# Stacking the second attention layer's queries by 128-row products instead of 64-row halves

## The chip, the cores and the metric

The program runs on all eight cores of one Trainium2 chip, in two dies: cores 0 to 3 and cores 4 to 7. Every core works alone on one eighth of the tokens, and no data pass between cores. The metric is the device time of one execution, in microseconds, of the slowest core. The engines named below are PE (TensorE's products; PEld is its weight loads), DVE (VectorE), ACT (ScalarE), POOL (GpSimd) and SP (SyncE, which issues DMAs).

## What is computed

Two blocks in sequence, each a gated cross-attention and a gated feed-forward part, on `x` of shape (4, 512, 256) with a context of the same shape and 16 heads of 16 features. The first block has rotary embeddings and a binarised feed-forward part, the second a pair mask and a mixture of eight experts. Only the second attention matters here:

```
query  = layernorm(x) @ W_q + b_q          # 16 heads of 16 features
key_   = ctx @ W_k + b_k
scores = einsum('bhqd,bhkd->bhqk', query, key_) / sqrt(16)
attn   = softmax(where(mask == 0, -1e9, scores))
x      = x + tanh(g_xattn[1]) * (attn @ value) @ W_o ...
```

A core holds 256 queries (two tiles of 128) and 512 keys of one batch entry.

## The kernel before

**Order.** One list of steps, `ORDER` (lines 84 to 109), is walked by every engine; each engine issues its own part of a step and waits on semaphores for the others. There is no scheduler. A step's first number is the layer: `QS.1.0.0` is layer 1 (the second attention), feature tile 0, half 0. Results of PE pass through eight banks of PSUM, and a region is written again only when its reader has drained it.

**High and low parts.** Queries and keys are split into a high part (`q_hi`, `k_hi`) and the remainder (`q_lo`, `k_lo`), both of the 32-bit type that PE multiplies in one pass. A score product of one head then contracts over a stack of 64 rows, four slots of 16: high and low parts set beside each other so that one product gives all the terms needed. Slot 3 takes the negated row maxima.

**Stacking.** `QH.l.ft` makes `q_hi` on ACT (line 832 in layer 1) and then `q_lo` on DVE (line 1068), 128 features by 256 queries. `QS.l.ft.half` (`stack_queries`, lines 476 to 485) puts the features of four heads into their stacks by products with 0/1 selection matrices `sel`. It has four products of 256 columns, high and low for each of two heads' pairs `i`. The selection matrix of a pair `i` is 128 by 128, and only its rows 32i to 32i+31 hold ones, since it is filled from the identity (lines 789 to 793) over a zeroed tile (line 1229). The products take rows 0 to 63 for half 0 and rows 64 to 127 for half 1. ACT, or DVE for `QS.1.0.1`, then copies the result to `q_op` (lines 849 and 1083). `KS` does the same for the keys with products of 32 rows (line 473).

**What follows.** `MAX.l.b.i.t` (line 513) is one head's scores for a tile of 128 queries, a product over 64 rows and 512 columns, used only for the row maximum that DVE takes (line 1101, 32 per layer). Even heads lie on rows 0 to 63 of `q_op` and `k_op`, odd ones on rows 64 to 127. `SC` (line 538) are the scores for the softmax, `PV` (line 557) the weighted values, `v` (line 497) the value projection. `WD` (line 688) is a product of a zero tile of 128 rows with 512 columns; nothing reads it.

**Places of the change.** `QS.1` stands in three places of the list:

```
kp.1.1.1 qp.1.0 QH.1.0 KH.1.1 WD.14 qp.1.1 QS.1.0.0 QS.1.0.1 QH.1.1 KS.1.1.0 MAX.1.0.0.0 QP.1.1 MAX.1.0.1.0
MAX.1.0.2.0 WD.38 MAX.1.0.3.0 BV.1 QS.1.1.0 WD.37 MAX.1.0.2.1
MAX.1.1.1.0 QS.1.1.1 MAX.1.1.0.1
```

Of the kernel before, what the change touches and what calls it, by code (L numbers as in the profile page):

```python
# [31 lines left out]
P = 128  # L32
# [6 lines left out]
STACK = 4 * HD  # L39
# [126 lines left out]
def bass_flamingo(nc, d, out):  # L166
    ctx = ExitStack()
    with ctx:
# [108 lines left out]
        def filled(ins, key):  # L277
            ins.then_inc(region_full[uses[key][0]], 1)
# [132 lines left out]
        def _(pe):  # L411
            def before(key):

                region, n = uses[key]
                if n:
                    pe.wait_ge(region_free[region], n)
                return VIEW[region]
# [58 lines left out]
            def stack_queries(l, ft, half):  # L476
                key = ("QS", l, ft, half)
                o = before(key).rearrange("p (h n) -> p h n", h=2)
                pe.wait_ge(qlo_ok, 2 * l + ft + 1)
                mine = slice(STACK * half, STACK * (half + 1))  # L480
                for j in range(2):
                    i = 2 * half + j
                    pe.matmul(o[:, j, :], sel[mine, QHI, i, :], q_hi[mine, :], start=True, stop=False)
                    mm = pe.matmul(o[:, j, :], sel[mine, QLO, i, :], q_lo[mine, :], start=False, stop=True)
                filled(mm, key)
# [198 lines left out]
            for e in plan:  # L684
# [12 lines left out]
                elif kind == "KS":  # L697
                    if e == ("KS", 0, 0, 0):
                        pe.wait_ge(sel_ok, 1)
                    stack_keys(*a)  # L700
                elif kind == "QS":
                    stack_queries(*a)
                elif kind == "v":
                    value_rows(*a)
# [18 lines left out]
                elif kind == "E":  # L723
                    l, b = a
                    wait_free(pe, ("O", l, b))
                    transposed(e, [o_heads[:, b % 2, t * P:(t + 1) * P] for t in range(QT)])
                elif kind == "OF":
                    l, ft = a
# [701 lines left out]
```

## Time and profile before

| | us |
|---|---|
| three runs | 170.46, 171.27, 173.14 (median 171.27) |
| the profiled execution | 169.83 |
| its span on the slowest core, core 3 | 168.1 |
| spans of the other seven cores | 161.3 to 164.4 |
| granted clock of PE, core 3 and core 1 | 0.949 and 0.979 (the other six 1.000) |

A granted clock of 1.00 is 2.4 GHz and one of 0.50 is 1.2 GHz; a mean between them says for what share of the time the core was at either. The spans of cores at 1.000 differ by 1.1 us. The times of all runs are those of the slowest core, so a single core that falls behind sets the result.

On the slowest core PE is busy for 161.0 us (96% of the span), DVE for 109.0 us, ACT for 95.3 us and POOL for 69.5 us. PE's figure is one of modelled ends and includes the products of the zero tile, so it says that PE is seldom without an instruction, not that it computes at its peak. The chain of work that ended last is 88% PE.

### The profile page before, as it was taken

What the parts mean: (1) busy time and instruction counts of PE and PEld (TensorE: products, weight loads), DVE (VectorE), ACT (ScalarE), POOL (GpSimd) and SP (SyncE); (2) the same over time, 40 slices, a digit from 0 to 9 for tenths busy, and PEclk for the clock granted to TensorE, in tenths of its full rate; (3) what the DMA queues carried; (4) which work ended last, traced back from release to release, by engine and by line L of the source; (5) the groups of instructions that cost most, each with busy time, mean ns of one, the idle gap of its engine ahead of it and who ended that gap; (6) DMA issues with size and microseconds to landing.
All of it is one profiled execution on the core that took longest, in us unless ns stands there. A gap on an engine that the chain in (4) does not pass through costs nothing.

```text
span 168.1 us, 3082 instructions; the slowest of 8 cores (161.3 to 168.1 us)
## 1 busy us (share of the span) xinstructions
PE 161.0 (96%) x1080; PEld 101.0 (60%) x1080; DVE 109.0 (65%) x275; ACT 95.3 (57%) x144; POOL 69.5 (41%) x67
## 2 busy tenths in 40 slices
PE   6999989999999999999999999999979889999996
PEld 2546436554444467887635543344435579999993
DVE  1426999979853047757386366898993435499573
ACT  3553576996898627803452055466975245966660
POOL 5130013589859936305900005910025290799000
PEclk9999999999999999999985555999999999999999
DMA  5899800903257001000000070000291000000001
GB/s 140 203 219 239 288 17 10 289 22 126 66 194 253 0 16 47 4 0 2 2 0 0 2 225 29 2 2 0 66 391 50 0 4 0 6 0 0 0 4 62
DMA packets 9263, 12.51 MB, mean 74 GB/s; under 512 B 768, under 2 KB 5760, under 8 KB 9248
## 3 DMA queue, kind: packets, MB, share of 16 engines
q1 hardware_dynamic: 8640, 11.83, 22.9%
q10 hardware_dynamic: 608, 0.49, 1.0%
q8 instruction: 9, 0.15, 0.3%
q14 instruction: 6, 0.05, 0.1%
HBM read 11.99 MB, written 0.26 MB: 73 GB/s over the span
## 4 chain that ended last, share of the span: by engine, by line
PE 88%; DVE 4%; issue 4%; ACT 2%; POOL 1%; DVEq 0%; ACTq 0%; POOLq 0%
PE ps L557 10%; PE ps L513 9%; PE ps L635 8%; PE ps L645 8%; PE ps L688 7%; PE ps L538 7%; PE ps L497 5%; PE ps L430 4%; PE ps L679 3%; PE ps L532 3%; PE ps L578 2%; PE ps L565 2%; PE ps L473 2%; PE ps L446 2%; PE ps L743 2%
## 5 line engine op out<-in xcount | busy, mean ns | idle before, releaser
L1101 DVE CUSTOM_DVE_ANT_0 junk<-ps,m_add_q 128x512 bf16<-128x512 f32 x32 | 20.8, 689 | 7.2 <-PE ps L513 6.7
L513 PE MATMUL ps<-k_op,q_op 64*128 64x512 f32 x64 | 23.1, 521 | 0.5 <-DVE max_q L1101 0.4
L1101 DVE CUSTOM_DVE_ANT_0 junk<-ps,m_key 128x512 bf16<-128x512 f32 x32 | 20.6, 687 | 2.4 <-PE ps L513 2.0
L1256 POOL TENSOR_SCALAR units_late<-stage 128x1024 fp32r<-128x1024 f32 x6 | 6.7, 1125 | 34.0 <-DMA stage<-in_units 34.0
L557 PE MATMUL ps<-probs,values 128*17 128x256 f32 x256 | 18.3, 383 | 0.2
L885 ACT ACTIVATE probs<-ps,key_bias 128x1024 f32<-128x1024 f32 x16 | 17.2, 1113 | 0.7 <-PE ps L538 0.6
L538 PE MATMUL ps<-q_op,k_op 64*128 64x256 f32 x128 | 15.7, 326 | 0.8 <-DVE probs L1110 0.8
L538 PEld LDWEIGHTS ps<-q_op,k_op 64*128 64x128 f32 x128 | 10.7, 195 | 9.7 <-issue 7.5
L513 PEld LDWEIGHTS ps<-k_op,q_op 64*128 64x128 f32 x64 | 9.7, 207 | 10.8 <-issue 6.8
L688 PE MATMUL ps<-idle 128*128 128x512 bf16 x48 | 15.5, 392 | 0.2 <-DVE q_lo L1068 0.2
L1258 POOL TENSOR_TENSOR units_late<-stage,units_late 128x1024 fp32r<-128x1024 f32 x6 | 15.0, 2494 | 0.5
L1197 DVE TENSOR_TENSOR hid<-sq,hid 128x512 fp32r<-128x512 f32 x10 | 9.8, 975 | 7.0 <-ACT hid L968 6.8
L885 ACT ACTIVATE probs<-ps 128x1024 f32<-128x1024 f32 x8 | 8.2, 1024 | 7.3 <-PE ps L538 7.3
L1209 DVE SCALAR_TENSOR_TENSOR x_tok<-ps,gate,x_tok 128x256 f32<-128x256 f32 x20 | 8.7, 477 | 2.7 <-PE ps L645 2.4
L873 ACT ACTIVATE probs<-probs 128x1024 f32<-128x1024 f32 x8 | 8.4, 1058 | 2.8 <-DVE probs L1110 2.7
L497 PE MATMUL ps<-w_att,ctx_t 128*128 128x256 f32 x32 | 10.0, 448 | 0.0
L1282 POOL TENSOR_TENSOR rstd<-var_e,minus_half 128x2 f32<-128x2 f32 x4 | 3.0, 744 | 17.0 <-DVE var_e L994 17.0
L557 PEld LDWEIGHTS ps<-probs,values 128*17 128x17 f32 x256 | 5.1, 96 | 7.7 <-issue 3.3
L1258 POOL TENSOR_TENSOR units_early<-stage,units_early 128x1024 fp32r<-128x1024 f32 x4 | 9.5, 2363 | 0.3
L1110 DVE TENSOR_TENSOR probs<-ps,m_add_k 128x1024 f32<-128x1024 f32 x8 | 9.3, 1217 | 0.2 <-issue 0.2
L1122 DVE RECIPROCAL rec<-ps 128x8 f32<-128x8 f32 x8 | 1.6, 205 | 11.1 <-PE ps L565 11.0
L1338 POOL TENSOR_TENSOR w_size<-stage 128x1024 f32<-128x1024 f32 (+1 forms) x2 | 3.1, 1544 | 12.7 <-ACT stage L929 12.6
(172 smaller groups left out, 343.0 us busy)
## 6 DMA issues: line engine op xcount, KB each, us to landing
stage<-in_units SPq DMA_DIRECT2D x5, 1024.0 KB, 5.4
stage<-in_w1T SPq DMA_DIRECT2D x1, 1024.0 KB, 13.4
stage<-in_w2T SPq DMA_DIRECT2D x1, 1024.0 KB, 15.3
ctx_t<-in_ctxT SPq DMA_DIRECT2D x2, 256.0 KB, 6.1
w_att<-in_l_wv SPq DMA_DIRECT2D x2, 256.0 KB, 5.7
w_att<-in_l_wo SPq DMA_DIRECT2D x2, 256.0 KB, 8.6
stage<-in_mask_q SPq DMA_DIRECT2D x1, 512.0 KB, 3.6
stage<-in_mask_k SPq DMA_DIRECT2D x1, 512.0 KB, 5.9
```

Source lines behind the costliest of these rows:

```text
L497: mm = pe.matmul(view(key)[:, j * D:(j + 1) * D], ctx_t[:, c, t * P:(t + 1) * P], w_att[:, W["v"], c, :], start=(c == 0), stop=(c == CT - 1))
L513: filled(pe.matmul(o, q_op[half, g, t * P:(t + 1) * P], k_op[half, key_group(l, g), :], start=True, stop=True), key)
L538: mm = pe.matmul(o[:, a, (i // 2) * Q:(i // 2 + 1) * Q], k_op[half, key_group(l, g), kt * P:(kt + 1) * P], q_op[half, g, :], start=alone, ...
L557: mm = pe.matmul(o[32 * i:32 * i + VW, :], values[:, l, kt, IN_BATCH * b + i, :], probs[:, s % PROB_SLOTS, i % 2, i // 2, :], start=(kt == ...
L635: mm = pe.matmul(o[:, 0, f * Q:(f + 1) * Q], unit(e)[:, a, 0, c * EF + f * P:c * EF + (f + 1) * P], (xT_hi, xT_lo)[b][:, c, :], start=(f = ...
L645: mm = pe.matmul(unit_rows(e, t), hid1[:, b, e % 2, f, t * P:(t + 1) * P], unit(e)[:, a, 1, f * D:(f + 1) * D], start=(f == 0 and j == 0), ...
L688: pe.matmul(before(e), idle[:, :], idle[:, :].unsqueeze(1).to_broadcast([P, S // P, P]), start=True, stop=True)
L885: drained(act.activation(o, view(e), ACT.Exp, scale=SCALE, **bias), e)
L1101: drained(dve.tensor_tensor_reduce(junk[:, len(maxima) % 2, :], view(e), mask, 1.0, LOWEST, ALU.add, ALU.max, max_q[:, l, col:col + 1]), e)
L1110: drained(dve.tensor_tensor(o, view(e).rearrange("p b (h n) -> p (b h) n", h=2), m_add_k[:, kt, :].unsqueeze(1).to_broadcast([P, IN_BATCH, ...
L1197: dve.tensor_tensor(hid1[:, 1, n % 2, :, :], sq1[:, n % 2, :, :], hid1[:, 0, n % 2, :, :].bitcast(F32), ALU.subtract).then_inc(h1_ok, 1)
L1258: pool.tensor_tensor(unit(e)[:, 1], src, unit(e)[:, 0].bitcast(F32), ALU.subtract).then_inc(unit_ok, 1)
```

## The change

The products of `QS` in layer 1 contract over all 128 rows. The added 64 rows of the selection matrix are zeros, so the sums are the same. Layer 0 is as it was. No instruction is added, removed or moved on any engine, and the semaphores are the same.

```diff
@@ -477,7 +477,7 @@
                 key = ("QS", l, ft, half)
                 o = before(key).rearrange("p (h n) -> p h n", h=2)
                 pe.wait_ge(qlo_ok, 2 * l + ft + 1)
-                mine = slice(STACK * half, STACK * (half + 1))
+                mine = slice(0, P) if l else slice(STACK * half, STACK * (half + 1))
                 for j in range(2):
                     i = 2 * half + j
                     pe.matmul(o[:, j, :], sel[mine, QHI, i, :], q_hi[mine, :], start=True, stop=False)
```

## Rows read from the trace of the kernel before

**Rows 1.** Cores: span, mean granted clock.
```profile
core 0: 162.4 us, clock 1.000
core 1: 164.4 us, clock 0.979
...
core 3: 168.1 us, clock 0.949
...
core 5: 161.3 us, clock 1.000
```

**Rows 2.** Stretches of core 3: us, PE, PEld, DVE, ACT, POOL busy, PEclk, DMA.
```profile
84.00:86.00 2.00, 1.83 (x9) 0.65 (x7) 1.53 (x3) 1.70 (x3) 0.00 (x1) 1.00 0.00 0
86.00:88.00 2.00, 2.00 (x7) 0.76 (x6) 1.96 (x8) 0.57 (x1) 0.00 (x0) 0.80 0.00 0
...
104.00:128.00 24.00, 22.80 (x227) 10.54 (x226) 21.38 (x49) 16.10 (x21) 8.53 (x5) 0.99 0.25 89
```

**Rows 3.** The same view of core 5.
```profile
84.00:86.00 2.00, 1.83 (x9) 0.61 (x7) 1.53 (x3) 1.66 (x3) 0.00 (x0) 1.00 0.00 0
```

**Rows 4.** The same view of core 1.
```profile
88.00:90.00 2.00, 2.00 (x8) 1.13 (x7) 1.47 (x5) 0.96 (x2) 0.00 (x0) 0.51 0.00 0
...
94.00:96.00 2.00, 2.00 (x9) 1.45 (x9) 1.28 (x4) 0.27 (x1) 0.00 (x0) 0.78 0.01 2
```

**Rows 5.** Chain of waits, core 5: start, us, what.
```profile
84.62 0.50 DVE q_lo L1068
...
88.38 0.12 PE ps L484
```

**Rows 6.** PE in order of time, core 5, first place: start, us, what.
```profile
82.88 0.48 PE L483 MATMUL ps<-q_hi,sel 64*128 64x256 f32 x2 [0.15 <-DVEq L1070]
83.08 0.28 PE L484 MATMUL ps<-q_lo,sel 64*128 64x256 f32 x1
...
83.44 0.28 PE L484 MATMUL ps<-q_lo,sel 64*128 64x256 f32 x1
...
84.44 0.56 PE L513 MATMUL ps<-k_op,q_op 64*128 64x512 f32 x2
```

**Rows 7.** The same view, core 5, second place.
```profile
87.25 0.49 PE L513 MATMUL ps<-k_op,q_op 64*128 64x512 f32 x1
87.67 0.39 PE L688 MATMUL ps<-idle 128*128 128x512 bf16 x1
87.99 0.49 PE L513 MATMUL ps<-k_op,q_op 64*128 64x512 f32 x1
88.00 0.39 PE L483 MATMUL ps<-q_hi,sel 64*128 64x256 f32 x1
...
88.45 0.28 PE L484 MATMUL ps<-q_lo,sel 64*128 64x256 f32 x1
88.66 0.39 PE L688 MATMUL ps<-idle 128*128 128x512 bf16 x1
```

**Rows 8.** The same view, core 5, third place.
```profile
92.27 0.50 PE L513 MATMUL ps<-k_op,q_op 64*128 64x512 f32 x1
92.60 0.28 PE L483 MATMUL ps<-q_hi,sel 64*128 64x256 f32 x1
92.72 0.28 PE L484 MATMUL ps<-q_lo,sel 64*128 64x256 f32 x1
...
93.19 0.49 PE L513 MATMUL ps<-k_op,q_op 64*128 64x512 f32 x1
```

**Rows 9.** DVE in order of time, core 5, around the first and third place.
```profile
83.75 0.69 DVE L1083 CAST q_op<-ps 128x512 fp32r<-128x512 f32 x1 [0.17 <-PE ps L484]
...
85.40 0.69 DVE L1101 CUSTOM_DVE_ANT_0 junk<-ps,m_add_q 128x512 bf16<-128x512 f32 x1 [0.29 <-DVE q_lo L1068]
...
93.72 0.69 DVE L1101 CUSTOM_DVE_ANT_0 junk<-ps,m_add_q 128x512 bf16<-128x512 f32 x1
```

**Rows 10.** PE in order of time, core 5: 128-row products of the experts.
```profile
130.35 1.07 PE L635 MATMUL ps<-xT_hi,units_early 128*128 128x256 f32 x8
```

## The prediction, made before the changed kernel ran

> **What bounds the kernel.** I read the cores first. The profiled execution took 169.83 us, and its slowest core, core 3, spans 168.1 us; 1.7 us lie around the span. The three timed runs have a median of 171.27 us, 1.4 us above this execution, which I keep in mind as spread and not as a term. Six cores have a granted clock of 1.000 and spans near 161 to 162 us; core 1 has 0.979 and 164.4 us, core 3 has 0.949 and 168.1 us [rows 1]. The program is the same on all. So the time reported is the time of a core whose TensorE clock fell to 1.2 GHz, and the ordinary work would end some 6 us earlier.
>
> Next, the busy time by stretches. On core 3 the clock is 1.00 from 84 to 86 us, 0.80 from 86 to 88 us, and from 104 us on the mean is 0.99 again [rows 2]. A mean of 0.80 over 2 us is 0.8 us at half clock, so it fell near 87.2 us. A mean of 0.99 over the 24 us from 104 allows at most another half a microsecond of it. That is about 17 us at 1.2 GHz, for a span 6.8 us longer than core 5's: 0.40 us lost for each one at the lower level, because other engines set part of the pace. Core 1 has 0.51 from 88 to 90 us and 0.78 from 94 to 96 us [rows 4]: it fell at about 88 us, was back before 95 us, and lost 2 to 3 us. Both fell at the same place of the program, four or five microseconds behind the first `QS.1` [rows 6].
>
> What had PE done there? From 83.4 to 88 us it ran products of 32 rows (`KS`), products of 64 rows (`MAX`), a few zero products, and short waits [rows 6, 7]. Ahead of that, and behind it from the value projection on, it runs 128-row products. Core 5, which kept its clock, shows the same 1.83 us busy of 2.00 from 84 to 86 us as core 3, which lost it [rows 2, 3]. Busy time does not tell the two apart, so it hangs on something that the cores do not share and that this trace does not show.
>
> For the instructions themselves I take core 5, which is undisturbed. The chain of waits runs there through `q_lo` at 84.62 us and through the second place's stacking products at 88.38 us [rows 5], so what is added in those places lengthens the core's time.
>
> **The change, part by part.** Sixteen products take 128 rows for 64. No DMA, wait, or instruction of another engine differs.
>
> *One product.* Four 64-row products on the same rows start 0.12 us apart (92.60, 92.72) [rows 8]. Eight 128-row products of 256 columns and of the same kind take 1.07 us including the last one's tail of some 0.28 us, 0.11 us apart [rows 10]. A product with twice the rows costs the same; what is lost is that it can no longer run beside one on the other rows.
>
> *First place, QS.1.0.0 with QS.1.0.1.* Now the two halves run side by side: eight products from 82.88 to the last start at 83.44 us [rows 6]. In sequence the second starts 0.20 us behind the first (83.08, as now) and the other six 0.117 us apart, the last at 83.78 us, 0.34 us later. Half 0 comes first in the list and is ready at the same time as before. Half 1 is waited for by DVE, which copies it at 83.75 us for 0.69 us [rows 9]: now from 84.09 to 84.78 us. ACT makes the next `q_hi` after it, but is busy until 84.1 us anyway, which hides most of the delay there. DVE's `q_lo` stood at 84.62 us and goes to 84.78, and with it all that follows: +0.16 us. The keys' products and the first two `MAX` products behind them move by up to 0.34 us; those two, 84.44 to 85.00 us [rows 6], then end at 85.34, still ahead of DVE's first maximum at 85.40 + 0.16 [rows 9]. That 0.2 us is their whole cover: were it gone, +0.34 would pass. Below: nothing, if half 1 were as early as today. I take 0.16.
>
> *Second place, QS.1.1.0.* A `MAX` product on rows 64 to 127 starts at 87.99 and the first stacking product, on rows 0 to 63, at 88.00 us: side by side [rows 7]. With 128 rows it waits for `MAX`. The nearest row for that is 87.25 to 87.67, a `MAX` product followed by one of 128 rows: 0.42 us. Then 0.45 us for the four (88.00 to 88.45) and 0.12 us to the zero product, which no longer changes the shape. That is 0.99 us from `MAX` to the zero product, against 0.67 (87.99 to 88.66): +0.32 us on the chain. The lower bound is zero again, if the chip packed it as now; the upper one 0.45, if none of the group ran under the `MAX` product.
>
> *Third place, QS.1.1.1.* It lies on rows 64 to 127, as the `MAX` before it, so nothing ran side by side. Its shape now differs from both neighbours: 0.42 for 0.33 us ahead (92.27 to 92.60 [rows 8]), and 0.1 us more for the first product's weights, as in the other places. The next `MAX`, 93.19 us, moves by 0.2. DVE takes it at 93.72 us, when it is ready to within some hundredths [rows 9]; PE itself is then held by DVE's maxima and has the room. I count 0.05 us, between 0 and 0.20.
>
> *Sum on an undisturbed core:* 0.16 + 0.32 + 0.05 = **0.53 us**, between 0 and 0.99 (0.34 + 0.45 + 0.20).
>
> The Trainium skill, "TensorEngine Tiling (Array Packing)", section "Theoretical Speedup", speaks against the change: contractions of 64 rows or fewer may run up to twice as fast when two share the array. By that, the pair in the first place would lose 4 x 0.117 = 0.47 us instead of the 0.34 that the rows show, and the sum would be nearer 0.66; the trace shows less than a doubling.
>
> *The clock.* The change puts eight full-height products, and 0.34 us more of them, directly before the stretch in which the clock fell, and four at its far end at 88 us, where core 1 and core 3 were already low. Whether fuller products beside a sparse stretch keep the clock up, or bring it back earlier, no row shows. The bounds are those of the cores [rows 1]: from no gain to the whole difference between core 3 and the cores at 1.000. I take the whole difference as likelier than any single other value, because the falls stand exactly between the two edited places and because six of eight cores passed there anyway, so that a little may do.
>
> The Trainium skill, "TensorE: Matmul & The Clock Gate", Part 1, says that the gate follows how busy the engine has been lately. By busy time alone this change adds a third of a microsecond, which is rival 1 with hardly any gain. On core 3 and core 5 the trace shows equal busy time with different clocks.
>
> **The forecast and its rivals.**
> *Forecast: no core falls in the typical run.* The slowest core is then like core 0 or 7, 162.4 us [rows 1], + 0.53 + 1.7 = **164.7 us**, own range 164.1 to 165.5. Chance 0.42.
> *Rival 1: the clock falls as before.* For it: all four executions known are far above 164 us, eight cores give eight occasions, and one is enough. The stretch of 64-row and 32-row products between the edited places is untouched. Then 169.83 + 0.53 = 170.4 for an execution like the profiled one and 171.27 + 0.53 = 171.8 at the median; range 170.4 to 173.7. Chance 0.40.
> *Rival 2: it falls, but is back sooner,* as on core 1, because the two later places now carry full rows: 164.4 + 0.53 + 1.7 = 166.7 us, up to 168.2 if it takes some 10 us. For it: core 1 shows that form. Against it: core 3 with the same work took 17 us. Chance 0.10, of which 0.08 below 167.8.
> *Rival 3: slower.* The delays move the sparse stretch later and the serial groups open the waits of the `MAX` stage, and a fallen core stays at 1.2 GHz into the score stage. At 0.40 us lost per us, 174.7 (2% above 171.27) is reached when 10.0 us are lost above 164.7, that is with 25 us at the low level, from 87 to past 112 us; 28 us would give 176. Against it: both fallen cores were back by 105 us, and the added products fill the array. Chance 0.08.
> *The change does nothing,* if the chip still ran the 128-row products under their neighbours: the sum is 0, which lies in the ranges above.
>
> **How the numbers follow.** The predicted time is the forecast's, 164.7 us. Repeats of this kernel differ by more than 1%, so a change of 2%, 3.4 us, is about what can be told from none. Faster by over 2%, below 167.8 us: 0.42 + 0.08 = 0.50. Within 2%: 0.40 + 0.02 = 0.42. Slower: 0.08. Since forecast and first rival hold nearly equal chances 7 us apart, the range has to span both: 164.0 to 172.8 us leaves out rival 3, the upper end of rival 1 and a little below the forecast.
>
> **What would show it.** The clock: all cores at 1.000 for the forecast; a core at 0.95 with 0.50 behind 87 us for rival 1; a short one, near 0.98, for rival 2. First place: the eight products one after another, the last some 0.3 us later than now against the first, and `q_lo` about 0.16 us later. Second place: 0.99 us from `MAX` to the zero product. On undisturbed cores the span grows by half a microsecond; if it shrinks or grows by more than one, the sum is wrong. A fall in another place of the program would make the argument on the clock wrong whatever the time.

## The result and the profile after

The changed kernel takes **164.56 us** (median of four runs, 164.12 to 164.88) where the kernel before takes 171.22 us (170.46 to 173.14). The ratio is 0.962, with an interval of 0.958 to 0.967; ratios leave out executions that stand out as disturbed. The forecast was 164.7 us.

The cores of the changed kernel's profiled execution; its time is 164.56 us, so 1.8 us lie around the longest span:

```profile
core 0: 162.7 us, clock 1.000
core 1: 162.6 us, clock 1.000
...
core 3: 162.6 us, clock 1.000
...
core 5: 162.2 us, clock 1.000
...
core 7: 162.8 us, clock 1.000
```

Against [rows 1], core 3 went from 168.1 to 162.6 us and core 1 from 164.4 to 162.6 us, while core 0 and core 5, which had kept their clock before, are 0.3 and 0.9 us longer. The gain is all in the clock, and the instructions themselves cost something. In the page's 40 equal slices, the granted clock of the slowest core, in tenths, has no low place left; the first line is the kernel before, the second the changed one:

```profile
PEclk9999999999999999999985555999999999999999
PEclk9999999999999999999999999999999999999999
```

Core 5 by stretches, to be read against [rows 2, 3]; the columns are the same:

```profile
84.00:86.00 2.00, 2.00 (x12) 0.97 (x10) 1.28 (x3) 1.87 (x3) 0.33 (x1) 1.00 0.00 0
86.00:88.00 2.00, 2.00 (x8) 0.84 (x7) 2.00 (x7) 0.45 (x2) 0.00 (x0) 1.00 0.00 0
```

PE is at 2.00 of 2.00 from 84 to 86 us instead of 1.83. The clock stays at 1.00, that is 2.4 GHz, as it does here on all eight cores.

PE in order of time on core 5, first and second place, against [rows 6, 7]:

```profile
83.24 0.36 PE L483 MATMUL ps<-q_hi,sel 128*128 128x256 f32 x1 [0.15 <-DVEq L1070]
83.43 0.28 PE L484 MATMUL ps<-q_lo,sel 128*128 128x256 f32 x1
...
84.12 0.28 PE L484 MATMUL ps<-q_lo,sel 128*128 128x256 f32 x1
...
84.98 0.69 PE L513 MATMUL ps<-k_op,q_op 64*128 64x512 f32 x2
...
88.40 0.50 PE L513 MATMUL ps<-k_op,q_op 64*128 64x512 f32 x1
88.83 0.39 PE L483 MATMUL ps<-q_hi,sel 128*128 128x256 f32 x1
...
89.29 0.28 PE L484 MATMUL ps<-q_lo,sel 128*128 128x256 f32 x1
89.41 0.39 PE L688 MATMUL ps<-idle 128*128 128x512 bf16 x1
```

This execution came to the first place 0.36 us later than the one before did, so all that follows is counted from the first stacking product (83.24 and 82.88 us). The last of the eight starts 0.88 us behind the first, against 0.56: 0.32 us more, and nothing side by side any longer. In the second place the first stacking product stands 0.43 us behind `MAX` instead of beside it, and the zero product 1.01 us behind `MAX`, against 0.67.

DVE in order of time on core 5, against [rows 9]:

```profile
84.43 0.69 DVE L1083 CAST q_op<-ps 128x512 fp32r<-128x512 f32 x1 [0.50 <-PE ps L484]
85.04 0.48 DVE L1068 SCALAR_TENSOR_TENSOR q_lo<-ps,consts,q_hi 128x256 fp32r<-128x256 f32 x1
85.80 0.69 DVE L1101 CUSTOM_DVE_ANT_0 junk<-ps,m_add_q 128x512 bf16<-128x512 f32 x1 [0.29 <-DVE q_lo L1068]
...
94.44 0.69 DVE L1101 CUSTOM_DVE_ANT_0 junk<-ps,m_add_q 128x512 bf16<-128x512 f32 x1 [0.16 <-PE ps L513]
```

The copy of half 1 starts 0.32 us later against the first product (1.19 for 0.87 us), but `q_lo` behind it only 0.06 us later (1.80 for 1.74), and the first maximum 0.04 us.

### The profile page after: what moved, and what is told of

It reads as the page before. It is cut to its first block, busy times and chain, and to the rows that moved or that the text cites. A ratio compares the mean times of both kernels' runs of the same rounds, so it can differ in the third digit from the quotient of the medians.

```text
span 162.8 us, 3082 instructions; the slowest of 8 cores (161.9 to 162.8 us)
## 1 busy us (share of the span) xinstructions
PE 155.9 (96%) x1080; PEld 99.0 (61%) x1080; DVE 108.5 (67%) x275; ACT 95.5 (59%) x144; POOL 69.4 (43%) x67
## 4 chain that ended last, share of the span: by engine, by line
PE 89%; DVE 4%; issue 4%; ACT 2%; POOL 1%; DVEq 0%; POOLq 0%
PE ps L557 11%; PE ps L513 9%; PE ps L635 9%; PE ps L645 8%; PE ps L688 7%; PE ps L538 7%; PE ps L430 5%; PE ps L497 4%; PE ps L679 4%; PE ps L473 2%; PE ps L578 2%; PE ps L565 2%; PE ps L532 2%; PE ps L446 2%; PE ps L743 2%
## 5 line engine op out<-in xcount | busy, mean ns | idle before, releaser
L513 PE MATMUL ps<-k_op,q_op 64*128 64x512 f32 x64 | 20.5, 468 | 0.5 <-DVE max_q L1101 0.4
L538 PE MATMUL ps<-q_op,k_op 64*128 64x256 f32 x128 | 15.0, 314 | 0.8 <-DVE probs L1110 0.8
L538 PEld LDWEIGHTS ps<-q_op,k_op 64*128 64x128 f32 x128 | 10.2, 184 | 8.5 <-issue 6.3
L513 PEld LDWEIGHTS ps<-k_op,q_op 64*128 64x128 f32 x64 | 8.9, 183 | 9.6 <-issue 5.0
L968 ACT CAST hid<-sq 128x512 fp32r<-128x512 f32 x10 | 6.2, 622 | 3.6 <-PE ps L645 3.5
```

Source lines behind the costliest of these rows:

```text
L513: filled(pe.matmul(o, q_op[half, g, t * P:(t + 1) * P], k_op[half, key_group(l, g), :], start=True, stop=True), key)
L538: mm = pe.matmul(o[:, a, (i // 2) * Q:(i // 2 + 1) * Q], k_op[half, key_group(l, g), kt * P:(kt + 1) * P], q_op[half, g, :], start=alone, ...
```

## The experiments

The question was which part of the edit keeps the clock, and by what: the rows, the longer work, or the shift of what follows. Every execution lists span and granted clock of each core, so besides the times I count core executions (one core in one execution) whose mean clock was below 1.000. The table counts every execution; it is the measure on which the readings below rest. A mean does not say where in the program the clock fell; only the one profiled execution of each run does. Cores at 1.000 are called undisturbed.

| kernel | executions | cores below 1.000 | executions with none | median us |
|---|---|---|---|---|
| before, beside the others (three chips) | 36 | 133 of 288 | 0 | 170.1 to 170.4 |
| changed | 16 | 8 of 128 | 11 | 164.56, 165.27, 166.03 |
| first place only | 16 | 22 of 128 | 1 | 170.92, 166.16, 166.79 |
| second and third place only | 10 | 36 of 80 | 0 | 170.50 |
| 64 rows, half 1 issued twice | 4 | 1 of 32 | 3 | 165.12 |
| 64 rows, one zero product more | 4 | 0 of 32 | 4 | 165.64 |
| 64 rows, PE idle instead | 4 | 6 of 32 | 1 | 169.36 |
| changed, one zero product less | 5 | 24 of 40 | 0 | 170.98 |
| half 1 alone at 128 rows | 4 | 3 of 32 | 1 | 168.14 |
| first place, more zero products at the start | 6 | 5 of 48 | 1 | 166.68 |

### The first place alone

```diff
-                mine = slice(0, P) if l else slice(STACK * half, STACK * (half + 1))
+                mine = slice(0, P) if l and ft == 0 else slice(STACK * half, STACK * (half + 1))
```

> Layer 1's first place alone (QS.1.0.0 and QS.1.0.1) at 128 rows, the second and third at 64 as before. Theory A, the full-height products directly ahead of the sparse stretch keep the clock: all eight cores at 1.000 and 164.2 to 164.5 us, below the changed kernel by the 0.3 us that its second place costs. Theory B, the later places matter (they bring a fallen clock back, or keep it): some core at 0.95 to 0.98 again and 168 to 172 us.

Measured: 170.92 us (166.65 to 171.35). By time this is a miss, and by theory B's words it would have been taken for the loss of the clock at 87 us. The trace says otherwise. Core 1 of this execution, 169.6 us long at a mean clock of 0.960, by stretches:

```profile
10.00:12.00 2.00, 2.00 (x4) 0.37 (x2) 0.00 (x0) 0.70 (x3) 1.56 (x5) 0.69 0.96 191
12.00:24.00 12.00, 12.00 (x24) 6.77 (x24) 3.55 (x7) 3.46 (x7) 0.01 (x1) 0.50 0.69 203
...
90.00:104.00 14.00, 13.73 (x64) 7.59 (x63) 11.61 (x33) 7.20 (x11) 2.21 (x1) 1.00 0.08 23
```

The clock is at half between about 11 and 24 us. This core is late from then on and reaches the first place only at 91.12 us; over the stretch behind it, 90 to 104 us, the clock is whole. What stands before this early fall, PE in order of time on the same core:

```profile
5.59 0.38 PE L688 MATMUL ps<-idle 128*128 128x512 bf16 x1
8.46 1.16 PE L750 MATMUL ps<-consts 128*128 128x128 f32 x8 [2.49 <-DMA consts<-in_consts]
```

PE waited 2.49 us for the load of the constants. This part of the program is the same in all kernels here. So there is a second place at which the clock can fall, and the edit does not touch it. In this profiled execution no core fell behind the first place.

### The first place alone, twice more, beside the changed kernel

> The first place alone at 128 rows once more, in more executions, because the last ones were held up in another part: in the profiled one core 1 waited 2.49 us for the constants and its clock fell near 10.8 us, while no core fell near 87 us. Theory A (the first place keeps the clock at 87 us; the early fall comes from a late load and belongs to no edit): most executions at 164.2 to 164.6 us with all cores at 1.000, none with a core at 0.949 or 0.979; any slow one has its fall before 25 us. Theory B (this form brings the early fall itself): again most executions at 166 to 171 us with one core at 0.96.

> The changed kernel beside the first place alone on one chip. Theory A: 164.5 us, 0.2 to 0.35 us above the first place alone where both have all cores at 1.000, and early falls about as often as there. Theory B: no early falls here, 164.5 us, against 166 to 171 us for the first place alone.

> The first place alone at 128 rows a third time, as the control of the last on the same chip. Without early falls 164.3 us; with them 166 us. If its 11 fallen cores of 80 were chance against 2 of 80 in the changed kernel, the two come closer here; if they belong to this form, again about 6 of 48.

> The changed kernel a third time, on the same chip as the last two. 164.5 to 165.3 us, cores at 1.000 spanning 0.35 to 0.45 us more than those of the first place alone. Theory A: 2 to 6 early falls of 48, as many as in the control. Theory B: at most 2.

Measured: the first place alone 166.16 us (164.43 to 166.64) and 166.79 us (165.20 to 188.70); the changed kernel on the same chips 165.27 us (164.82 to 166.35) and 166.03 us (164.57 to 171.23). In the three profiled executions of the first place alone five cores fell, at 10.8, 10.8, 11.4, 21.3 and 22.6 us, and none later; in the three of the changed kernel none fell. So the first place alone does hold the clock at 87 us wherever a trace was taken.

The falls near 22 us have a neighbour that is worth seeing. Core 5 of the profiled execution in the last experiment below, PE in order of time and by stretches:

```profile
19.27 0.49 PE L473 MATMUL ps<-k_hi,sel 32*128 32x512 f32 x2
19.93 0.40 PE L483 MATMUL ps<-q_hi,sel 64*128 64x256 f32 x2
...
21.43 1.04 PE L513 MATMUL ps<-k_op,q_op 64*128 64x512 f32 x3
```

```profile
22.00:24.00 2.00, 2.00 (x3) 0.54 (x3) 1.86 (x6) 2.00 (x2) 0.00 (x0) 0.64 0.00 0
```

This is the first attention's own run of `KS`, `QS` in two 64-row halves side by side, and `MAX`, the same kind of stretch as the one at 87 us, and all kernels here leave it as it was. All four traced falls between 21.3 and 22.6 us stand 3 to 4 us behind its first `KS` product. That full rows there would keep these clocks is not shown; no run tried it.

Of the executions without a trace only clock and span of each core are known, but the two can be read together. In the traces, cores that fell near 87 us ended at 164.4 to 166.5 us for a mean clock of 0.979, at 166.4 and 166.6 us for 0.969 and at 168.1 and 168.6 us for 0.949. Two that fell near 11 us ended at 167.3 us for 0.980 and at 169.6 us for 0.960: a fall at the start cost more for the same time at the low clock. By this, an estimate, two cores of the first place alone look like falls near 87 us, 0.979 with 164.9 us and 0.979 with 164.7 us, though the expectation had said that no core would be at 0.979. In the changed kernel the two cores at 0.950, with 169.3 and 169.5 us in one execution, look like them too. So neither form is shown to be free of the fall near 87 us; it became rare.

Its undisturbed cores span 161.91, 162.09 and 162.03 us on average, those of the changed kernel 162.48 and 162.39 us beside the last two: 0.4 us less, about what was expected. The times were missed: most of the first six were to be at 164.2 to 164.6 us with all cores at 1.000, and one was. This is still no better kernel: its medians are above the changed kernel's each time. It has 22 of 128 cores below 1.000 against 8 of 128. Five of the 22 come from one execution, the one of 188.70 us; without it, the third pair has 6 of 40 against 6 of 48. Nothing before 80 us differs between the two programs, so why more cores lost their clock here stays open, and chance is not excluded.

### The second and third place alone

> The mirror of the last: the second and third place (QS.1.1.0, QS.1.1.1) at 128 rows, the first at 64 as before. Theory A: the clock falls near 87 us as in the kernel before, 169 to 173 us, perhaps a shorter fall since full-height products come at 88 us. Theory B: no fall, 164.5 us.

Measured, as theory A said: 170.50 us (168.15 to 171.29), a ratio of 1.002 (0.999 to 1.006) to the kernel before. 36 of 80 core executions fell, 45% as against 46% of the kernel before. Core 0 of its profiled execution, at 0.949 and 168.6 us:

```profile
86.00:88.00 2.00, 2.00 (x7) 0.76 (x6) 1.98 (x8) 0.53 (x1) 0.00 (x0) 0.79 0.00 0
88.00:90.00 2.00, 2.00 (x6) 1.05 (x6) 1.25 (x3) 0.58 (x1) 0.00 (x0) 0.50 0.00 0
...
104.00:128.00 24.00, 22.82 (x222) 10.45 (x220) 22.24 (x51) 16.43 (x21) 6.97 (x5) 1.00 0.26 89
```

It is the picture of [rows 2]: down near 87 us, back near 104 us. Two more of its cores fell at 87.9 and 88.5 us, and one at 22.4 us. Full rows at 88 us and 93 us neither keep the clock nor bring it back in time to help. They cost about what the changed kernel costs: undisturbed cores span 162.45 us, 0.5 us more than those of the kernel before on the same chip (161.95).

### 64 rows, but half 1 issued twice

```diff
                     mm = pe.matmul(o[:, j, :], sel[mine, QLO, i, :], q_lo[mine, :], start=False, stop=True)
+                    if l and ft == 0 and half == 1:
+                        pe.matmul(o[:, j, :], sel[mine, QHI, i, :], q_hi[mine, :], start=True, stop=False)
+                        mm = pe.matmul(o[:, j, :], sel[mine, QLO, i, :], q_lo[mine, :], start=False, stop=True)
```

> All stacking products at 64 rows as before, but the four of QS.1.0.1 are issued twice (the second time with the same result), so PE works 0.47 us longer there and half 1 is ready later than in the changed kernel (0.47 for 0.34 us), on half the rows. If delay or longer PE work in the first place is what keeps the clock: all at 1.000 and 164.3 to 164.8 us. If the rows are what counts: cores still fall, 169 to 173 us, though perhaps fewer of them, since some 64-row work is added too.

Measured: 165.12 us (164.53 to 166.38), 1 of 32 cores below 1.000. PE in order of time on core 5:

```profile
83.33 0.48 PE L483 MATMUL ps<-q_hi,sel 64*128 64x256 f32 x2 [0.15 <-DVEq L1073]
...
84.36 0.28 PE L487 MATMUL ps<-q_lo,sel 64*128 64x256 f32 x1
```

The last stacking product starts 1.03 us behind the first, where it was 0.56 us in the kernel before, and all are of 64 rows. The clock held, so full rows are not needed. What the changed kernel brings could be its longer work at the first place.

### One zero product more

The list of the kernel before with `WD.50` behind `QS.1.0.1`, which is PE's line 688 once more.

> The kernel before with one zero product of 128 rows by 512 columns (0.21 us) behind QS.1.0.1, which stay at 64 rows. If any full-height product in that place keeps the clock, zero data too: all at 1.000 and 163.9 to 164.5 us, nothing else changed. If it takes the changed kernel's own products: cores fall, 169 to 173 us. In between, fewer fallen cores per run than in the kernel before.

Measured: 165.64 us (165.25 to 165.88), 0 of 32 below 1.000. With it the clock held as well as with the forms before. It does more than was expected of it, though: it needs a free PSUM region, and waits for one. PE on core 5:

```profile
84.38 0.28 PE L484 MATMUL ps<-q_lo,sel 64*128 64x256 f32 x1
85.20 0.39 PE L688 MATMUL ps<-idle 128*128 128x512 bf16 x1 [0.55 <-ACT q_op L849]
85.52 0.50 PE L473 MATMUL ps<-k_hi,sel 32*128 32x512 f32 x2
```

0.55 us of waiting for ACT and then the product move the keys' products by 0.8 us. That goes with the span of its undisturbed cores, 162.78 us, the longest but for the last kernel below, and the median is 1.1 us above the changed kernel's first. The run mixes a shift with added work, so the next one takes the shift alone.

### PE idle instead

```diff
                 key = ("KS", l, ft, half)
+                if (l, ft, half) == (1, 1, 0):
+                    wait_free(pe, ("QS", 1, 0, 0))
                 o = before(key)
```

> The kernel before, all products at 64 rows, but PE waits ahead of the keys' products (KS.1.1.0) until ACT has copied QS.1.0.0: 0.4 to 0.5 us of idle in place of work, with what follows moved by as much. If the shift in time of what follows is what keeps the clock: all cores at 1.000 and 164.2 to 164.8 us. If it takes work of PE: falls as in the kernel before or more, 170 to 173 us.

Measured: 169.36 us (164.65 to 171.33), 6 of 32 below 1.000, in three of four executions. Core 1 of the profiled one, PE in order of time and then by stretches:

```profile
84.48 0.28 PE L486 MATMUL ps<-q_lo,sel 64*128 64x256 f32 x1
85.29 0.50 PE L475 MATMUL ps<-k_hi,sel 32*128 32x512 f32 x2 [0.54 <-ACT q_op L851]
```

```profile
84.00:86.00 2.00, 1.46 (x14) 0.89 (x14) 1.66 (x3) 0.96 (x2) 1.01 (x1) 1.00 0.00 0
86.00:88.00 2.00, 2.00 (x10) 0.92 (x10) 1.64 (x6) 1.11 (x1) 0.00 (x0) 1.00 0.00 0
88.00:90.00 2.00, 2.00 (x8) 0.66 (x5) 1.72 (x6) 1.11 (x1) 0.00 (x0) 0.53 0.00 0
```

PE is idle for 0.54 us, and the clock falls at 88 us as before. The keys' products stand 1.37 us behind the first stacking product (85.29 and 83.92 us), for 0.90 in the kernel before; in the forms that held the clock it was 1.08 (changed), 1.23 (half 1 twice) and 1.70 us (one zero product more). Shift alone does not hold it. Yet 6 of 32 is less than the 15 that the rate of the kernel before would give. The shift has a share in the effect, or four executions are too few; this stays open.

### The changed kernel with one zero product less

The list of the changed kernel without `WD.21`, one of two zero products that stand 2 us behind the first place.

> The changed kernel without one of the two zero products that stand behind the first MAX products (WD.21, 0.22 us of full-height work 2 us behind the first place). If the changed kernel is only just above what keeps the clock: cores fall again in some or all executions, 168 to 172 us. If it has room: all at 1.000 and 164.2 to 164.6 us, up to 0.2 us less than the changed kernel.

Measured: 170.98 us (167.86 to 172.04), 24 of 40 below 1.000, and no execution without. Core 0 and then core 4 of the profiled one:

```profile
86.00:88.00 2.00, 1.86 (x8) 0.72 (x7) 1.83 (x5) 0.57 (x1) 0.00 (x0) 0.94 0.00 0
88.00:90.00 2.00, 2.00 (x5) 0.67 (x3) 1.40 (x6) 1.11 (x1) 0.00 (x0) 0.50 0.00 0
```

```profile
88.00:90.00 2.00, 2.00 (x8) 0.92 (x8) 2.00 (x7) 0.78 (x1) 0.00 (x0) 1.00 0.00 0
90.00:92.00 2.00, 2.00 (x8) 1.23 (x8) 1.08 (x4) 0.80 (x2) 0.00 (x0) 0.57 0.00 0
```

Taking 0.21 us of zero products away gives back nearly the whole gain (170.98 us against 165.27 us of the changed kernel on the same chip), although all sixteen stacking products have 128 rows. Five of the eight cores fell between 87.8 and 90.3 us. The changed kernel is only just on the right side.

This also limits what may be said of the cause. Less the one zero product, this kernel still has some 0.1 us more of PE's work there than the kernel before (0.32 less 0.21), and yet as many cores fell or more: 24 of 40 against 46 of 96 on the same chip. So the added work as a sum does not explain it. When it comes may matter too; no run here separates the two.

### Half 1 alone at 128 rows

> Only QS.1.0.1 at 128 rows; QS.1.0.0 and the later places at 64. Its products then run behind those of QS.1.0.0, as in the changed kernel, with half the added rows. If one group in sequence is enough to keep the clock near 87 us: hardly a core at 0.949 or 0.979, 164.2 to 164.6 us but for early falls. If both halves have to be full: 10 or more of the 32 core executions fall, 168 to 171 us.

Measured: 168.14 us (165.58 to 169.03), 3 of 32 below 1.000. The time lies above the expected one, and again the trace puts the one fall of the profiled execution at the start: core 7, at 10.4 us, behind a wait of 1.18 us for the constants. None fell near 87 us. For the stretch at 87 us, one group run behind the other is enough as far as the one trace shows; the other two fallen cores, 0.98 with 167.2 us and 0.99 with 165.6 us, do not have the clock and span of the traced falls near 87 us either.

### More zero products at the start

The first place alone with `WARM_START` 18 for 14.

> The first place alone at 128 rows, and 18 zero products at the start in place of 14 (0.9 us more of them at 2.4 GHz). In the profiled executions so far the three cores that waited 1.88 us or more for the constants lost their clock near 11 us, and none with a shorter wait. Theory A (early falls come from that wait): they become rare, and the kernel is at 164.3 to 165.2 us with the median below the changed kernel's; the added products may cost up to 0.9 us where the constants come early. Theory B (early falls have another cause): as many as before, 5 or so of 48, 166 us.

Measured: 166.68 us (165.41 to 168.75), 5 of 48 below 1.000, which is what theory B named; the control beside it had 166.79 us and 11 of 48. Nothing was gained, and undisturbed cores span 162.82 us, 0.8 us more than the control's 162.03. Its profiled execution has a fall at 22.6 us on a core that had waited only 0.67 us for the constants. The four traced falls near 11 us stand behind waits of 1.18 to 2.49 us for the constants, but cores with waits of 1.50, 1.52 and 1.60 us kept their clock there. So such a wait does not decide by itself, it does not stand before all early falls, and a longer start is no way to a better kernel. Measured each against the kernel before on its own chip, the changed kernel has ratios of 0.962, 0.970 and 0.969, and the others 0.970 and 0.974 (the first place alone), 0.974 (half 1 twice, one zero product more, and this one) and 0.975 (half 1 alone at 128 rows). None is shown to be better.

## Why the prediction was right, and where its steps were off

**What bounds the kernel: right.** The time is that of a core whose clock fell, in the one traced execution near 87 us. In all 36 further executions of the kernel before, the slowest core had a mean clock of 0.979 or less.

**The clock: right in place and size, and only a judgement in its reason.** The forecast put the effect on full rows beside a sparse stretch, and gave it 0.42 against 0.40 for no effect, with no row that decided between them. That it came true rests in part on luck. The first place does it. The later two do nothing for it (36 of 80 falls with them alone), though the forecast had counted the four products at 88 us in its favour and rival 2 rested on them. Nor do the rows decide: half-height products issued twice and a zero product held the clock too. The forms that held it share that PE is occupied 0.2 to 0.5 us longer between 83 and 86 us, but the changed kernel less one zero product, with some 0.1 us more, lost it as often as the kernel before, so how the added work acts stays open. The step from the trace's sparse stretch to "full rows" was the weak one. Its reading that PE runs 128-row products again from the value projection on was too simple as well: `MAX` products of 64 rows stand among them at 92.27 and 93.19 us [rows 8].

**The sign that would have refuted it.** A fall in another place of the program was to make the argument on the clock wrong. Such falls came, near 11 and 22 us, in six of the profiled executions of other forms, none in the three of the changed kernel. They do not take the effect at 87 us away, but the forecast had counted only one place where a core can lose its clock. The later medians of the changed kernel are 165.27 and 166.03 us, with 8 fallen cores in twelve executions; the second median lies above the forecast's own range of 164.1 to 165.5 us.

**Rival 1, the clock falls as before,** did not come, but it was near: one zero product less brings it back at 170.98 us, inside its range of 170.4 to 173.7. Two of the sixteen executions of the changed kernel took 169.53 and 171.23 us. They have no trace; by clock and span together the second, with two cores at 0.95, looks like falls near 87 us, and the first, with 0.98 at 167.8 us, like an early one. Rival 2 (a shorter fall, 166.7 us) has its time in three others, 166.17 to 166.95 us, with one core at 0.99 each; if the traces of the first place alone are a guide, these were early falls, and not for the reason given. Rival 3 did not show.

**Core time: 0.53 us forecast, 0.4 measured.** From the first stacking product to the first product of the experts (line 635) the median of undisturbed cores in the profiled executions went from 46.00 to 46.38 us. Over all executions their mean span grew by 0.41 us on one chip (162.07 to 162.48) and by 0.27 us on another (162.12 to 162.39). Term by term, on core 5:

*First place, 0.16 forecast, 0.06 measured* (`q_lo`), and the first place alone has the same 0.06 us at the experts (46.06 for 46.00) with spans equal to those of the kernel before. The mis-sized term is DVE's copy: the sum let `q_lo` wait for its end, 0.69 us, whereas DVE starts the next instruction 0.61 us behind the start of one (84.43 to 85.04). That gives 84.70 in place of 84.78 us in the numbers of the forecast. The two `MAX` products moved by 0.18 us and not by 0.34, since the keys' products had stood 0.34 us behind the last stacking product for their own wait, and now stand 0.20 behind it. The cover that the forecast called thin was not used.

*Second place, 0.32 forecast.* The price on PE is right: 1.01 us from `MAX` to the zero product, for 0.99 worked out from [rows 7]. Half of it is absorbed before the third place, whose `MAX` stands 9.56 us behind the first product against 9.39, 0.17 us later. The value projection is where it goes. It started 1.04 us behind the zero product in the kernel before, and now starts 0.83 us behind it; the first two lines are the kernel before, the last two the changed one:

```profile
88.98 0.79 PE L513 MATMUL ps<-k_op,q_op 64*128 64x512 f32 x2
89.70 1.13 PE L497 MATMUL ps<-w_att,ctx_t 128*128 128x256 f32 x4
...
89.73 0.50 PE L513 MATMUL ps<-k_op,q_op 64*128 64x512 f32 x2
90.24 1.13 PE L497 MATMUL ps<-w_att,ctx_t 128*128 128x256 f32 x4
```

The second `MAX` ahead of it used to start 0.29 us behind the first, for DVE to free its region; now the two start together at 89.73 us. The forecast had read this place as PE's own time from the chain.

*Third place, 0.05 forecast, about 0.18 measured.* PE on core 5:

```profile
92.80 0.50 PE L513 MATMUL ps<-k_op,q_op 64*128 64x512 f32 x1
93.23 0.39 PE L483 MATMUL ps<-q_hi,sel 128*128 128x256 f32 x1
...
93.90 0.92 PE L513 MATMUL ps<-k_op,q_op 64*128 64x512 f32 x2
```

From `MAX` over the four to the next `MAX` it is 1.10 us for 0.92, as forecast. But DVE took that `MAX` as soon as it was ready, and so its chain moved in full: 94.44 us is 11.20 behind the first product, for 10.84 before, 0.36 us. The forecast had named DVE's slack there as some hundredths and then counted as if PE's slack were the one that mattered. The errors of the second and third term have opposite signs and nearly cancel.

The rule in the Trainium skill, "TensorEngine Tiling (Array Packing)", "Key Properties", that a change of the tiling mode drains the engine, fits what the third place shows: with the shape changed, the first stacking product stands 0.43 us behind `MAX`, and 0.33 us where both had 64 rows [rows 8]. Such a cost of 0.1 us at the change is what the sum had used. At the group's end the trace shows none: the next `MAX` starts 0.21 us behind the last stacking product (93.69 to 93.90 us), against 0.24 us in the kernel before (92.95 to 93.19 us), where no shape changed.

## What to carry over

Where eight cores run the same program and the time is the slowest one's, look at the granted clock of every core before pricing instructions: here some 6 us hung on a stretch of a few microseconds, and an edit that adds 0.4 us to every core made the kernel 4% faster. Count cores below full clock over many executions, since one slow core of eight sets the time, and look in a trace at where a fall stands before blaming an edit for it. A term that passes through another engine wants start-to-start spacing of its instructions and the slack of that engine, not durations.

## What the hardware showed that was not expected

PE lost its clock without a long pause: in the changed kernel less one zero product PE was counted busy for 1.86 of 2.00 us or more in the stretches of core 0 and core 4 around the fall. One zero product of 0.21 us decided between 24 of 40 and 8 of 128 fallen cores in the changed kernel. Added to the kernel before, one zero product, or 0.47 us of half-height products, went with 0 and 1 of 32, where that kernel has 133 of 288. Whole executions far out of line came as well, 188.7 us for the first place alone with two cores at 0.80 and 0.83, and 189.2 us for the kernel before with four between 0.79 and 0.83; nothing here explains them.
